# Layer-0 cross attention: an even plan of maxima and products over a step's slots, and other places for the wide weight loads

## The chip, the cores and the metric

The kernel runs on all 8 cores of one Trainium2 chip, in one launch. The metric is the device time in microseconds of the slowest core. Each core computes layer 0 for all eight sequences by itself; from the layer-2 attention on it works on its own sequence. In this text PE is TensorE, DVE is VectorE, ACT is ScalarE, POOL is GpSimd and SP is SyncE, whose queue issues all DMAs.

## The reference, cut to what matters

A decoder of four layers, each with self attention, cross attention and a feed-forward part. What the change touches is the cross attention of layer 0, over 8 sequences of 56 tokens with 16 heads of 8, against a context of 1500 tokens of width 128 for each sequence:

```python
def setup_inputs(...):   # x (8, 56, 128), ctx_1024 (8, 1500, 128)
    ...
x = x + _L0_attn_ref(_layernorm(x), ...)
x = x + _L0_xattn_ref(_layernorm(x, axis=-1), ctx_1024, L0_xattn_Wq, L0_xattn_Wkv, L0_xattn_Wout)
x = x + _L0_ffn_ref(_layernorm(x, axis=-1), ...)
```

Keys and values come from the context, queries and keys are turned by a rotary embedding, the scores get a softmax over the 1500 context tokens, and the heads' outputs go through a projection. The next part (called l0f in the kernel) is a self attention with 8 wide heads and a mixture of 8 experts; its weights are the wide loads.

## The kernel before, in words

One sequence of the eight is a slot. The attention runs as steps b = -1 to 8 (`steps0`). In step b the scores of slot b are computed (`has_d`), the maxima of slot b+1 (`has_c`), and keys and values are prepared for slot b+3 (`has_b`, so up to step 4). Step -1 is the head.

A step has 13 places m = 0 to 12, here called slots of the step where no confusion with a sequence can arise. The strings `X0_PLAN` (steps 0 to 8) and `X0_HEAD` (step -1) say which small pieces of work stand at which place, split by `|`; `X0_MAXIMA` and `HEAD_MAXIMA` say how many of the 12 maxima stand there. Each of the five engines walks the same plan in its own queue; `ACT_LATE` and `DVE_LATE` shift kinds of pieces to a later place on ACT and on DVE. All order between engines is by semaphores.

The kinds of pieces are:

- T: high and low fp16 halves of the transposed context CXT (ACT copies, POOL subtracts), three of 500 columns. K and R: keys and their turned twins, three fp16 matmuls each on PE, multiplied by the rotary factors on DVE, added on POOL after R. H: fp16 halves of the finished keys (ACT, then POOL). V: values, 12 matmuls each on PE, copied by ACT.
- G: the Gram matrix of a sequence's context, four pieces on PE, and N: its copy by ACT. `G_SLOT` gives the three steps (-1, 2, 5) that have one; the other slots' Gram matrices are made elsewhere.
- DG and SH: DVE turns the negated maxima into a diagonal, PE sums it into one row, ACT copies it into row 96 of the next slot's queries (`QUERY_STACKS`), so that the score matmul subtracts the maximum by itself. F: denominators and division for the slot before. Q: the rotation of the other slots' queries, in the head alone.

On PE a place m does, in this order: `score_unit(m)` (four matmuls into one of two score banks), products of the probabilities with the values (`pv_unit`), the maxima of this place (`max_unit`, one 500-column matmul into one of two banks, reduced by DVE at L1021), and the other pieces. At the first place of a step PE waits for `sh_copied`. ACT at place m does T and SH, then the exponential of score m (L965), then V, H and N. Products of probabilities trail the scores: the last two of a slot (10 and 11) come at places 0 and 1 of the next step (`LAG` is 2).

SP's queue in step b is: the context load `load_ctxt(b+4)` into CXT, once T of slot b+3 is done (L723); `keep_keys(b+3)` after H (L734), which writes the finished keys to DRAM; once all scores of step b are out, six small loads of queries (L805); three loads that bring the keys back into the place that scores used (`stack_keys`, L783); then `load_ctx` (L728), late context loads (L767) and, by the table `WIDE_LOADS`, a part of the next layer part's weights into WB (`load_wide`, L2344): the projections in step 0 (signal `proj_in`), the experts' weights in steps 1 and 6 and the output projection in step 8 (signal `big0_in`). The region of WB from `THIRD_CTXT` on also holds the third buffer of context halves and of stacked keys.

POOL splits the projections into halves in six pieces (`split_proj`, L1063 to L1065, from step 5), after it has seen `proj_in`. In l0f ACT and POOL split the experts (L1116, L1123, L1124); `split_expert_act` and the output projection wait for `big0_in`.

Ahead of the head, `x0_pe` normalises, projects queries, computes the first two pieces of G of slot 2, waits for its ctx load, multiplies the query rows out, and does the other two pieces of G. The order in SP's main block there is `stack_keys(0)`, `keep_keys(1)`, `load_ctx(2)`, `stack_keys(1)`.

`keep_clock(n, times)` issues matmuls whose result nobody reads.

Of the kernel before, what the change touches and what calls it, by code (L numbers as in the profile page):

```python
# [16 lines left out]
B, S, D = 8, 56, 128  # L17
# [52 lines left out]
for _name, _n in SMALL:  # L70
# [19 lines left out]
X0_PLAN = "G0|G1 T0|G2 T1|G3 T2|N0||K0 R0|DG0 K1|R1 SH0 V0|K2 R2 H0|V1 H1|V2 F0 H2|"  # L90

X0_HEAD = "T0 T1 T2|N0||K0 R0|H0|K1 R1|H1|K2 R2|Q0|DG0|SH0|Q1|H2"
HEAD_MAXIMA = (0, 2, 2, 2, 1, 1, 1, 1, 2, 0, 0, 0, 0)

X0_BANKS = {"F0": 2, "K0": 7, "R0": 2, "K1": 7, "R1": 1, "K2": 1, "R2": 2, "G0": 7,
            "G1": 7, "G2": 7, "G3": 7, "V0": 7, "V1": 1, "V2": 7, "SH0": 2}

ACT_LATE, DVE_LATE = {"V": 1, "H": 1, "R": 1}, {"F": 1, "T": 1}
MAX_BANKS, SCORE_BANKS = (0, 5), (3, 4)

X0_MAXIMA = (2, 2, 2, 1, 2, 2, 1, 0, 0, 0, 0, 0, 0)
LAG = 2
# [40 lines left out]
def build(nc, small, big0, big1, ctx, ctxt, mrow, mcol, rope, pads, out, scratch):  # L143
# [5 lines left out]
    with es:  # L149
# [629 lines left out]
        def stack_keys(sp, slot):  # L779
# [9 lines left out]
            0: (0, BAT["wo"], 0, "proj_in"),  # L789
            1: (BAT["w1"], THIRD_CTXT, BAT["w1"], "big0_in"),  # L790
            6: (THIRD_CTXT, NBIG, THIRD_CTXT, "big0_in"),
            8: (BAT["wo"], BAT["w1"], 0, "big0_in"),
        }
        BIG1_PARTS = [(1024, 4096), (4096, 6144), (6144, 8192), (8192, 10240), (10240, NBIG)]

        def x0_sp(sp):
# [10 lines left out]
            def step(b, has_d, has_c, has_b):  # L807
# [20 lines left out]
                if b in WIDE_LOADS:  # L828
                    load_wide(sp, b)
# [6 lines left out]
        def x0_pe(pe):  # L836
# [6 lines left out]
            for c in (0, 1):  # L843
                prep_pe(pe, "G", 2, c, 7, read)
# [9 lines left out]
            for c in (2, 3):  # L854
                prep_pe(pe, "G", 2, c, 7, read)

            def step(b, has_d, has_c, has_b):
# [23 lines left out]
                def score_unit(m):  # L881

                    need(pe, "e_ready", b * KJ + m + 1 - len(SCORE_BANKS))
# [33 lines left out]
                if has_d:  # L917
                    pe.wait_ge(sem("sh_copied"), b + 1)
                if b == 0:
                    pe.wait_ge(sem("x0_split"), 3)  # L920
                for m, (maxima, other) in enumerate(lead0(b)):
                    if has_d and m < KJ:
                        score_unit(m)

                    if m < LAG and b > 0:
                        pv_unit(b - 1, KJ - LAG + m)
                    elif LAG < m < KJ and has_d:
                        for k in ((0, 1) if m == LAG + 1 else (m - LAG,)):
                            pv_unit(b, k)
                    if has_c:  # L930
                        for c in maxima:
                            max_unit(c)
# [10 lines left out]
        def x0_act(act):  # L943
# [8 lines left out]
            def step(b, has_d, has_c, has_b):  # L952
                u1 = (b + 1) % 2
                for m, (maxima, other) in enumerate(lead0(b, ACT_LATE)):
                    for kind, c in other:
                        if kind == "T" and has_b:
                            prep_act(act, kind, b + 3, c, None)
                        if kind == "SH" and has_c:
# [1655 lines left out]
```

## Time and profile before

| | before |
|---|---|
| median of 3 runs | 641.81 us (640.86 to 642.43) |
| the profiled execution | 644.69 us |
| its slowest core, first to last instruction | 642.9 us |
| PE busy | 560.9 us (87%) |
| DVE busy | 346.0 us (54%) |
| ACT busy | 333.1 us (52%) |
| POOL busy | 206.8 us (32%) |
| chain that ended last, by engine | PE 50%, DVE 24%, ACT 9%, DMA 7% |

The cross attention of layer 0 lies between some 110 and 295 us on the slowest core. Busy shares are means over stages with different limits, so they only say where to look; what a stage is worth is read from its own stretch. In the timeline a row is an instruction or several alike that follow each other, with start, duration, engine, line, what it writes and reads, and in brackets how long the engine stood idle before it and what ended that. All matmuls have line L256, since one helper issues them; they are told apart by their tiles. WSO holds the weights of K, V and R; `R<-` or `WB<-` with 128x500 outputs are K and R, `WSO,R` with 128 columns is V, `QS,KS 97*125` is a score, `XC`, `SQ`, `RS` or `PX` with `VA` is a product, `KS,QS 96*128` a maximum.

### The profile page before, as it was taken

The numbers are of one execution on the slowest core, as the hardware profiler recorded it, in microseconds if no ns is written. First come the engines' busy times: TensorE is split into PE (matmuls) and PEld (weight loads), VectorE is DVE, ScalarE is ACT, GpSimd is POOL, SyncE is SP. The second block draws the span as 40 slices with busy tenths as digits, with TensorE's granted clock in tenths as the row PEclk, the third lists the DMA queues.
The fourth block names the chain that finished last, engine by engine and source line by source line (L and its number), as shares of the span: only waits on it lengthen the run. The fifth ranks groups of instructions, "written<-read, shape, count | busy, mean of one in ns | idle before, by whom it ended". The sixth has DMA issues, their size and how long they took to land.

```text
span 642.9 us, 14147 instructions; the slowest of 8 cores (623.6 to 642.9 us)
## 1 busy us (share of the span) xinstructions
PE 560.9 (87%) x5983; PEld 367.0 (57%) x5983; DVE 346.0 (54%) x672; ACT 333.1 (52%) x630; POOL 206.8 (32%) x168
## 2 busy tenths in 40 slices
PE   4979888578999999999979888997779889999897
PEld 2335665334666567677447554444657677566566
DVE  1488432176666775612477623664564563653563
ACT  2122444024645655564967625996437465277373
POOL 1593322053644557800209990000035710000000
PEclk8587789775999999999999876999899998899998
DMA  8610145515488653851000010001711615200000
GB/s 259 208 45 2 49 88 155 93 49 141 139 240 256 168 139 126 203 160 55 8 2 3 1 34 0 2 2 47 313 49 49 80 21 71 30 2 2 2 2 3
DMA packets 14244, 52.97 MB, mean 82 GB/s; under 512 B 4444, under 2 KB 4700, under 8 KB 12902
## 3 DMA queue, kind: packets, MB, share of 16 engines
q1 hardware_dynamic: 14182, 52.07, 30.3%
q8 instruction: 47, 0.77, 0.5%
q14 instruction: 15, 0.12, 0.1%
HBM read 44.18 MB, written 7.89 MB: 81 GB/s over the span
## 4 chain that ended last, share of the span: by engine, by line
PE 50%; DVE 24%; ACT 9%; DMA 7%; issue 5%; POOL 5%; SPq 0%; DVEq 0%; ACTq 0%; POOLq 0%
PE PS L256 49%; DMA R<-ctx 5%; DVE MX L1021 4%; DVE KS L704 2%; DVE MX L2156 2%; POOL WB L1123 2%; DMA W<-small 2%; POOL WB L1124 2%; ACT R L1374 1%; ACT R L1382 1%; DVE PX L534 1%; ACT RS L320 1%; DVE DG L1043 1%; ACT KS L1180 1%; DVE Z L555 1%
## 5 line engine op out<-in xcount | busy, mean ns | idle before, releaser
L1021 DVE TENSOR_REDUCE MX<-PS 128x1 f32<-128x500 f32 x96 | 60.3, 673 | 31.7 <-PE PS L256 31.2
L256 PE MATMUL PS<-IDH 128*128 128x256 f16 x504 | 69.6, 282 | 0.0
L256 PEld LDWEIGHTS PS<-IDH 128*128 128x128 f16 x504 | 50.1, 104 | 12.0 <-issue 3.0
L714 POOL TENSOR_TENSOR KS<-KS 128x500 f32<-128x500 f32 x24 | 29.8, 1240 | 81.1 <-DVE KS L704 81.1
L256 PEld LDWEIGHTS PS<-QS,KS 97*125 97x125 f16 (+1 forms) x480 | 45.3, 144 | 14.5 <-issue 3.5
L256 PE MATMUL PS<-QS,KS 97*125 97x112 f16 (+1 forms) x480 | 49.7, 228 | 0.7 <-ACT QS L960 0.7
L256 PE MATMUL PS<-KS,QS 96*128 96x500 f16 (+1 forms) x120 | 46.2, 416 | 4.5 <-DVE MX L1021 2.1
L256 PE MATMUL PS<-QS,WB 128*128 128x448 f16 (+1 forms) x240 | 46.4, 311 | 0.0
L1861 POOL TENSOR_SCALAR WB<-WB 128x512 f32<-128x512 f32 x8 | 12.6, 1579 | 101.5 <-ACT DG L1849 80.4
L256 PE MATMUL PS<-KS 56*64 56x56 f32 (+3 forms) x616 | 31.4, 237 | 9.5 <-DVE KS L1695 2.3
L256 PE MATMUL PS<-R 125*128 125x128 f32 (+2 forms) x202 | 32.6, 313 | 7.4 <-DMA R<-ctx 7.1
L256 PEld LDWEIGHTS PS<-KS 64*64 64x64 f32 (+3 forms) x616 | 28.9, 150 | 16.7 <-ACT KS L1405 5.0
L704 DVE TENSOR_TENSOR KS<-PS,KS 128x500 f32<-128x500 f32 x48 | 30.4, 669 | 13.7 <-PE PS L256 13.6
L256 PEld LDWEIGHTS PS<-R 125*128 125x128 f32 (+2 forms) x202 | 28.9, 218 | 13.3 <-issue 12.0
L256 PEld LDWEIGHTS PS<-QS,WB 128*128 128x128 f16 (+1 forms) x240 | 22.9, 116 | 20.5 <-issue 9.3
L2156 DVE TENSOR_REDUCE MX<-PS 128x1 f32<-128x500 f32 x48 | 30.3, 673 | 7.8 <-PE PS L256 7.6
L1123 POOL TENSOR_SCALAR WB<-WB 128x512 f32<-128x512 f32 x16 | 24.9, 1558 | 27.0 <-ACT WB L1116 27.0
L256 PE MATMUL PS<-R,WSO 128*128 128x500 f16 x126 | 33.2, 393 | 0.2 <-DVE R L1561 0.2
L693 ACT ACTIVATE R<-KS 128x500 f16<-128x500 f32 x24 | 14.9, 620 | 33.8 <-POOL KS L714 33.8
L717 POOL TENSOR_TENSOR R<-KS,R 128x500 f16<-128x500 f32 x24 | 27.1, 1139 | 9.3 <-ACT R L693 8.8
L1202 DVE TENSOR_TENSOR KS<-KS 128x448 f16<-128x448 f32 x32 | 19.4, 623 | 18.4 <-ACT KS L1180 18.4
L312 ACT ACTIVATE SQ<-PS 128x224 f32<-128x224 f32 (+1 forms) x27 | 8.6, 321 | 35.7 <-PE PS L256 35.5
(374 smaller groups left out, 1196.7 us busy)
## 6 DMA issues: line engine op xcount, KB each, us to landing
KS<-k_halves SPq DMA_DIRECT2D x26, 375.0 KB, 6.8
k_halves<-R SPq DMA_DIRECT2D x10, 750.0 KB, 3.9
R<-ctxt SPq DMA_DIRECT2D x9, 750.0 KB, 13.1
R<-ctx SPq DMA_DIRECT2D x8, 750.0 KB
WB<-big SPq DMA_DIRECT2D x4, 1024.0 KB, 13.7
WB<-big SPq DMA_DIRECT2D x2, 1536.0 KB, 9.9
W<-small SPq DMA_DIRECT2D x1, 2280.5 KB, 11.7
WB<-k_halves SPq DMA_DIRECT2D x6, 375.0 KB, 5.5
```

The lines of the kernel that those rows point to most:

```text
L256: return PE.matmul(out_, l, r, start=start, stop=stop, skip_group_check=skip)
L312: A.activation(part(name, SQ, h), centred(name, h), ACT.Square).then_inc(sem("square_ready"), 1)
L693: A.activation(KHL[:, 0, cut], KT[:, c, 0, :], ACT.Copy).then_inc(sem("k_high"), 1)
L704: V.tensor_tensor(KT[:, c, r, :], PS[:, n, 0:500], ROPE_K[:, r * SK + c * 500:r * SK + (c + 1) * 500], ALU.mult).then_inc(sem("k_free"), 1)
L714: G.tensor_tensor(KT[:, c, 0, :], KT[:, c, 0, :], KT[:, c, 1, :], ALU.add).then_inc(sem("k_whole"), 1)
L717: G.tensor_tensor(KHL[:, 1, cut], KT[:, c, 0, :], KHL[:, 0, cut], ALU.subtract).then_inc(sem("k_split"), 1)
L1021: V.tensor_reduce(MX[:, u1, c:c + 1], PS[:, MAX_BANKS[c % len(MAX_BANKS)], 0:500], AX.X, ALU.max).then_inc(sem("m_done"), 1)
L1123: link(pool, "pool_chain", G.tensor_scalar(raw, raw, SPLIT_GAIN, None, ALU.mult))
L1124: G.tensor_tensor(halves[:, 1], raw, halves[:, 0], ALU.subtract).then_inc(sem("proj_split"), 1)
L1202: V.tensor_tensor(HH[:, m % 4, 1, :], HW[:, m % 4, :], HH[:, m % 4, 0, :], ALU.subtract).then_inc(sem("l0f_low"), 1)
L1861: link(pool, "pool_chain", G.tensor_scalar(raw, raw, SPLIT_GAIN, None, ALU.mult))
L2156: V.tensor_reduce(MX[:, o, c:c + 1], PS[:, OWN_MAX_BANKS[c % 3], 0:500], AX.X, ALU.max).then_inc(sem("own_max"), 1)
```

## The change

X0_PLAN starts with K and R of a step and has V, F, DG, G and SH after them. T is no longer in it; in its place stands U, which is T for slot b+4 at places 9 to 11 (steps -1 to 3 only), in ACT's and POOL's queues. The maxima are one at most places and two at places 3 and 7, over places 0 to 9; the first of a place comes ahead of the score unit on PE. Products come in pairs at odd places. The wait for `sh_copied` stands in the first score unit, behind the first maximum. `ACT_LATE` no longer shifts R, `DVE_LATE` shifts F by 3. G of slot 2 moves from the preamble into the head, and clock-keeping matmuls stand in its place. The banks are dealt out anew. V0 on ACT gets one more wait (`p_ready` of the slot before).

Of the wide loads, the projections' goes from step 0 to step 4; the experts' two parts of steps 1 and 6 become one load (4 MB) after the cross attention, when x is ready; `big0_in` counts to 32 instead of 48. `stack_keys(1)` comes before `load_ctx(2)`.

```diff
--- before.py
+++ after.py
@@ -87,18 +87,18 @@
 Q_HALF, K_HALF = (0, 0, 1), (0, 1, 0)
 STACK0, SHIFTROW = 3 * R0, 96
 
-X0_PLAN = "G0|G1 T0|G2 T1|G3 T2|N0||K0 R0|DG0 K1|R1 SH0 V0|K2 R2 H0|V1 H1|V2 F0 H2|"
-
-X0_HEAD = "T0 T1 T2|N0||K0 R0|H0|K1 R1|H1|K2 R2|Q0|DG0|SH0|Q1|H2"
-HEAD_MAXIMA = (0, 2, 2, 2, 1, 1, 1, 1, 2, 0, 0, 0, 0)
-
-X0_BANKS = {"F0": 2, "K0": 7, "R0": 2, "K1": 7, "R1": 1, "K2": 1, "R2": 2, "G0": 7,
-            "G1": 7, "G2": 7, "G3": 7, "V0": 7, "V1": 1, "V2": 7, "SH0": 2}
-
-ACT_LATE, DVE_LATE = {"V": 1, "H": 1, "R": 1}, {"F": 1, "T": 1}
+X0_PLAN = "K0|R0|K1|R1|K2 H0|R2|V0 H1|V1|V2 H2|F0 U0|DG0 G0 G1 U1|G2 G3 U2|SH0 N0"
+
+X0_HEAD = "T0 T1 T2|||K0|R0|K1|R1 H0|K2|R2 H1|Q0|G0 G1 G2 G3|DG0 N0|SH0 H2|Q1 U0 U1 U2"
+HEAD_MAXIMA = (0, 2, 2, 1, 1, 1, 1, 1, 1, 2, 0, 0, 0, 0)
+
+X0_BANKS = {"F0": 1, "K0": 7, "R0": 1, "K1": 2, "R1": 7, "K2": 1, "R2": 2, "G0": 7,
+            "G1": 7, "G2": 7, "G3": 7, "V0": 7, "V1": 1, "V2": 2, "SH0": 2}
+
+ACT_LATE, DVE_LATE = {"V": 1, "H": 1}, {"F": 3}
 MAX_BANKS, SCORE_BANKS = (0, 5), (3, 4)
 
-X0_MAXIMA = (2, 2, 2, 1, 2, 2, 1, 0, 0, 0, 0, 0, 0)
+X0_MAXIMA = (1, 1, 1, 2, 1, 1, 1, 2, 1, 1, 0, 0, 0)
 LAG = 2
 
 
@@ -786,10 +786,9 @@
 
 
         WIDE_LOADS = {
-            0: (0, BAT["wo"], 0, "proj_in"),
-            1: (BAT["w1"], THIRD_CTXT, BAT["w1"], "big0_in"),
-            6: (THIRD_CTXT, NBIG, THIRD_CTXT, "big0_in"),
+            4: (0, BAT["wo"], 0, "proj_in"),
             8: (BAT["wo"], BAT["w1"], 0, "big0_in"),
+            9: (BAT["w1"], NBIG, BAT["w1"], "big0_in"),
         }
         BIG1_PARTS = [(1024, 4096), (4096, 6144), (6144, 8192), (8192, 10240), (10240, NBIG)]
 
@@ -825,7 +824,7 @@
                     load_late(sp, 5)
                 if b in (6, 7):
                     load_late(sp, b)
-                if b in WIDE_LOADS:
+                if b in WIDE_LOADS and b <= B:
                     load_wide(sp, b)
 
             steps0(step)
@@ -840,8 +839,7 @@
                 mm(PS[:, QUERY_BANKS[n][0], cols], w("l0x_q"), Y[:, cols]).then_inc(sem("x0_ends"), 1)
                 mm(PS[:, QUERY_BANKS[n][1], cols], w("l0x_qr"), Y[:, cols]).then_inc(sem("x0_ends"), 1)
             read = {0: ("x0_split", 2), 1: ("q_stacked", 2), 2: ("q_stacked", 2), 5: ("x0_split", 1), 7: ("g_copied", 2)}
-            for c in (0, 1):
-                prep_pe(pe, "G", 2, c, 7, read)
+            keep_clock(5, 6)
             pe.wait_ge(sem("rest_in"), 16)
             pe.wait_ge(sem("x0_split"), 2)
             for g in range(G0):
@@ -851,8 +849,7 @@
                         last = mm(PS[r0:r1, 1 + g // 2, at_:at_ + 2 * S], QUERY_ROWS[:, rows_ + r0:rows_ + r1],
                                   QH[:, x, 0:2 * S])
             last.then_inc(sem("x0_ends"), 1)
-            for c in (2, 3):
-                prep_pe(pe, "G", 2, c, 7, read)
+            keep_clock(5, 4)
 
             def step(b, has_d, has_c, has_b):
                 u, u1 = b % 2, (b + 1) % 2
@@ -880,6 +877,10 @@
 
                 def score_unit(m):
 
+                    if m == 0:
+                        pe.wait_ge(sem("sh_copied"), b + 1)
+                    if m == 0 and b == 0:
+                        pe.wait_ge(sem("x0_split"), 3)
                     need(pe, "e_ready", b * KJ + m + 1 - len(SCORE_BANKS))
                     for g in range(G0):
                         last = mm(PS[0:KP, SCORE_BANKS[m % 2], g * 112:(g + 1) * 112].rearrange("p (h t) -> p h t", h=2),
@@ -914,21 +915,21 @@
                     mm(PS[:, n, 0:500], qs0(b + 1)[0:STACK0, g, :, :],
                        ks0(b + 1, STACK0)[:, g, third * 500:(third + 1) * 500]).then_inc(sem("m_ready"), 1)
 
-                if has_d:
-                    pe.wait_ge(sem("sh_copied"), b + 1)
-                if b == 0:
-                    pe.wait_ge(sem("x0_split"), 3)
                 for m, (maxima, other) in enumerate(lead0(b)):
+                    if has_c:
+                        for c in maxima[:1]:
+                            max_unit(c)
                     if has_d and m < KJ:
                         score_unit(m)
 
-                    if m < LAG and b > 0:
-                        pv_unit(b - 1, KJ - LAG + m)
-                    elif LAG < m < KJ and has_d:
-                        for k in ((0, 1) if m == LAG + 1 else (m - LAG,)):
+                    if m == 1 and b > 0:
+                        for k in (KJ - 2, KJ - 1):
+                            pv_unit(b - 1, k)
+                    elif m % 2 and m > 1 and has_d:
+                        for k in (m - 3, m - 2):
                             pv_unit(b, k)
                     if has_c:
-                        for c in maxima:
+                        for c in maxima[1:]:
                             max_unit(c)
                     for kind, c in other:
                         if {"V": has_c and has_d, "F": b > 0, "K": has_b, "R": has_b, "G": b in G_SLOT, "SH": has_c}.get(kind, False):
@@ -955,6 +956,8 @@
                     for kind, c in other:
                         if kind == "T" and has_b:
                             prep_act(act, kind, b + 3, c, None)
+                        if kind == "U" and has_b and b < B - 4:
+                            prep_act(act, "T", b + 4, c, None)
                         if kind == "SH" and has_c:
                             act.wait_ge(sem("sh_ready"), b + 2)
                             A.activation(QUERY_STACKS[(b + 1) % 3][SHIFTROW:SHIFTROW + 1], PS[SHIFTROW:SHIFTROW + 1, bank0(kind, c), :],
@@ -966,6 +969,8 @@
                                      ).then_inc(sem("e_ready"), 1)
                     for kind, c in other:
                         if kind == "V" and has_c and has_d:
+                            if c == 0:
+                                need(act, "p_ready", b * KJ)
                             prep_act(act, kind, b + 1, c, bank0(kind, c))
                         if kind == "H" and has_b:
                             prep_act(act, kind, b + 3, c, bank0(kind, c))
@@ -1071,6 +1076,8 @@
                     for kind, c in other:
                         if kind in ("T", "R", "H") and has_b:
                             prep_pool(pool, kind, b + 3, c)
+                        if kind == "U" and has_b and b < B - 4:
+                            prep_pool(pool, "T", b + 4, c)
                     if m in (4, 10):
                         for n in range(6):
                             if PROJ_SPLITS[n] == (b, m):
@@ -1108,7 +1115,7 @@
 
         def split_expert_act(act, i):
 
-            act.wait_ge(sem("big0_in"), 48)
+            act.wait_ge(sem("big0_in"), 32)
             if i >= 4:
                 act.wait_ge(sem("proj_split"), 6 + i - 3)
             else:
@@ -1347,7 +1354,7 @@
                                   PT[:, b % 2, g * 128 + 64 * h:g * 128 + 64 * h + S])
                 last.then_inc(sem("l0f_o"), 1)
             pe.wait_ge(sem("l0f_oc"), B)
-            pe.wait_ge(sem("big0_in"), 48)
+            pe.wait_ge(sem("big0_in"), 32)
             for g in range(8):
                 last = mm(bank(2), WB[:, g * 128:(g + 1) * 128], OA[:, g, :], g == 0, g == 7)
             last.then_inc(sem("l0f_proj"), 1)
@@ -2333,14 +2340,12 @@
         def load_wide(sp, b):
 
             first, end, place, signal = WIDE_LOADS[b]
-            if b < 1:
-                sp.wait_ge(*x_is(1))
             if place == 0 and first:
 
                 sp.wait_ge(sem("proj_split"), 6)
             if end == NBIG:
 
-                sp.wait_ge(sem("s_ready"), b * KJ)
+                sp.wait_ge(*x_is(2))
             sp.dma_start(WB[:, place:place + end - first], big0[:, first:end]).then_inc(sem(signal), 16)
 
         @block.sync
@@ -2367,11 +2372,11 @@
             sp.wait_ge(sem("scratch_out"), 16)
             stack_keys(sp, 0)
             keep_keys(sp, 1)
+            stack_keys(sp, 1)
             load_ctx(sp, 2)
-            stack_keys(sp, 1)
             x0_sp(sp)
 
-            sp.wait_ge(*x_is(2))
+            load_wide(sp, 9)
             sp.wait_ge(sem("late_g"), 1)
             sp.dma_start(CXO, ctxt[0]).then_inc(sem("own_ctx_in"), 16)
```

## Rows read from the trace of the kernel before

**Rows 1.** The page's first line

```profile
span 642.9 us, 14147 instructions; the slowest of 8 cores (623.6 to 642.9 us)
```

**Rows 2.** Busy time by stretch: us and instructions of each engine, granted clock, DMA share, GB/s

```profile
148.30:171.50 23.20, 22.92 (x305) 14.34 (x307) 13.73 (x21) 11.50 (x23) 10.10 (x9) 0.72 0.61 160
171.50:189.90 18.40, 17.48 (x310) 11.34 (x310) 13.42 (x23) 11.17 (x24) 10.32 (x10) 1.00 0.77 226
189.90:210.90 21.00, 20.44 (x341) 14.80 (x341) 13.94 (x23) 11.50 (x25) 10.41 (x10) 1.00 0.77 231
210.90:229.80 18.90, 17.98 (x317) 11.80 (x316) 13.84 (x23) 11.32 (x24) 10.35 (x10) 1.00 0.57 147
...
248.70:265.40 16.70, 15.88 (x317) 12.82 (x319) 8.92 (x16) 8.72 (x19) 16.09 (x15) 1.00 0.57 153
265.40:281.70 16.30, 14.24 (x305) 10.28 (x301) 9.11 (x18) 8.43 (x16) 5.26 (x6) 1.00 0.85 210
```

**Rows 3.** Timeline of PE before and at the head

```profile
122.43 2.90 PE L256 MATMUL PS<-R 125*128 125x128 f32 x12 [6.40 <-DMA R<-ctx]
...
125.26 3.59 PE L256 MATMUL PS<-QH,W 128*64 128x112 f16 x16
...
131.50 1.04 PE L256 MATMUL PS<-KS,QS 96*128 96x500 f16 x2
```

**Rows 4.** Timeline of PE in step 3

```profile
220.13 0.81 PE L256 MATMUL PS<-R,WSO 128*128 128x500 f16 x3
...
220.78 0.39 PE L256 MATMUL PS<-QS,KS 97*125 97x112 f16 x4
...
226.21 0.91 PE L256 MATMUL PS<-WSO,R 128*125 128x128 f16 x12
226.95 0.39 PE L256 MATMUL PS<-QS,KS 97*125 97x112 f16 x4
227.27 0.39 PE L256 MATMUL PS<-SQ,VA 125*17 125x56 f32 x16
227.59 0.91 PE L256 MATMUL PS<-WSO,R 128*125 128x128 f16 x12
```

**Rows 5.** Timeline of ACT in step 3

```profile
227.38 0.54 ACT L965 ACTIVATE PX<-PS 125x448 f32<-125x448 f32 x1 [0.33 <-PE PS L256]
...
227.82 0.59 ACT L689 ACTIVATE VA<-PS 125x512 f32<-125x512 f32 x1
...
228.29 0.62 ACT L693 ACTIVATE R<-KS 128x500 f16<-128x500 f32 x1
```

**Rows 6.** Timeline of DVE in steps 3 and 5

```profile
220.50 1.76 DVE L1043 TENSOR_TENSOR DG<-IDH,MM 128x512 f16<-128x512 f16 x1
...
259.13 0.69 DVE L1043 TENSOR_TENSOR DG<-IDH,MM 128x512 f16<-128x512 f16 x1
```

**Rows 7.** Timeline of SP, after the head and in step 3

```profile
147.71 0.64 SPq L811 DMA_DIRECT2D q_halves<-QH  x1
...
155.67 0.39 SPq L723 DMA_DIRECT2D R<-ctxt  x1
...
212.31 0.33 SPq L734 DMA_DIRECT2D k_halves<-R  x1
...
218.36 0.42 SPq L723 DMA_DIRECT2D R<-ctxt  x1
```

**Rows 8.** DMA issues of three stretches, last number us to landing: at 155.67, 218.36, 87.18

```profile
R<-ctxt SPq DMA_DIRECT2D x1, 750.0 KB, 15.0
...
R<-ctxt SPq DMA_DIRECT2D x1, 750.0 KB, 9.7
...
R<-ctxt SPq DMA_DIRECT2D x1, 750.0 KB, 18.2
```

**Rows 9.** DMA issues of the whole span, and instructions of line L1116

```profile
WB<-big SPq DMA_DIRECT2D x1, 2250.0 KB, 13.9
...
L1116 ACT ACTIVATE WB<-WB x16: 613/615/630, 337.5 to 372.9; 128x512 f16<-128x512 f32 x16
```

## What the change is expected to do

> **What bounds the kernel now.** I read the spans first: the cores take 623.6 to 642.9 us, core 1 the longest [rows 1], and the time of a run is that core's. Then I cut the layer-0 cross attention into its steps, from the first exponential of a step to the first of the next. Step 0 takes 23.2 us with a granted clock of 0.72, steps 1, 2, 3 take 18.4, 21.0 and 18.9 us at full clock (step 4's row is step 3's again), steps 5 and 6 take 16.7 and 16.3 [rows 2]. In step 3 PE is busy 17.98 of 18.9 us and DVE 13.84, but a busy PE overlaps its own ends, so I price PE by start to start. Before the head PE stands 6.40 us for the ctx load of slot 2, from 116.0 us, and the first maximum of the head starts only at 131.5 [rows 3].
>
> Prices on PE at full clock [rows 4]: one K or R unit of three matmuls 0.65 us (220.13 to 220.78), a V unit 0.74, a score unit 0.32, a product unit 0.32. A maximum's 500-column matmul is a third of a K unit, 0.22. A step with preparation is then 6x0.65 + 3x0.74 + 12x0.32 + 12x0.32 + 12x0.22 + 0.6 for F and SH = 17.0 us, in a step of 18.9. The other 1.9 is waiting, mostly in the five slots that hold two maxima: two reductions on DVE come to 1.3 us there (0.65 each by its busy time, about 12 of them in 13.84), PE's share of such a slot only to 1.1. In step 6 there is no K or R, PE's sum is 13.1 and the step 16.3 [rows 2]: 3.2 of waiting.
>
> **The change, part by part.** *Preamble.* G of slot 2 leaves it, and with it the wait of 6.40 us and two blocks of matmuls (2.9 us the first) [rows 3]. Six clock-keeping matmuls (some 0.7) come before the 16 query-row matmuls, which took 3.59 us [rows 3] at half clock and should take 1.8 to 3.6. With ACT's copies (0.9) the first maximum starts at 119.5 to 121.3 instead of 131.5: 10 to 12 us earlier on core 1.
>
> *Head.* 18 DVE units of 0.6, two rotations and DG bring SH to some 14 us after the first maximum; G of slot 2 now lies in that time (2.9 or, at half clock, 5.8 us). Its ctx load goes out behind stack_keys(1), some 7 us later than before; the maxima and K/R ahead of G cover that, and without the cover it would cost as much. New on ACT are three U (T of slot 3) in front of step 0's first exponential, 1.6 us, and on POOL three more of about 1.1, the first of which K0 of step 0 waits for. The head takes 17.5 us to that exponential where it took 16.8: 0.7 lost.
>
> *Step 0.* From here the ctxt load for slot 4 decides. U0 stands on ACT in front of exponential 9, and behind it are all later exponentials, V2, H2 and SH. Before, the load went out 8.0 us after the query halves (147.71 to 155.67 [rows 7]) and landed after 15.0 [rows 8]. The halves are ready 16 us after the new head's start, 135.7; so the load goes out at 143.7 to 144.3 and lands near 159.2. From U0 to SH ACT has 3 U, 3 exponentials, V2 and H2: at 0.44 per exponential and 0.47 to 0.52 for the others [rows 5] that is 3.9 us, then 0.6 for SH's copy, so step 1's first exponential comes at 164.2. Before: 171.5. That is 7.3 earlier, 5.0 with a head at half clock. I take 7.0. A half-clock stretch in step 0, as before, is hidden: its first nine slots then end at about 158.
>
> *Steps 1 to 3.* The maxima are one or two to a slot over ten slots and products go in pairs, so DVE's two-in-a-slot wait goes (reductions and K/R units come to 9 units of 0.6 over the first six slots' 8.6 us). Late next is ACT. Score 8 starts on PE 12.4 us into the step; behind its exponential ACT has four exponentials, V1, V2, H2 and three U, 4.8 us, then SH (0.6), and the next step's first score waits for that: 12.4 + 0.4 + 4.8 + 0.6, less 0.2 for the maximum that stands ahead = 18.0 us. Second, a loop over SP: from U0 to H2 on ACT and POOL 3.3 us, from keep_keys to the ctxt load 6.05 us (212.31 to 218.36 [rows 7]), landing 9.7 [rows 8]: 19.05 us from one U0 to the next. Nothing shows this loop with the T so near behind its load; below by the lone landing it would not bind, above the row of 15.0 us stands, worth 5.3 more a step. I take 9.7, because the wide loads that shared the queue in steps 1 and 2 are gone. Walked through, step 1 is 19.0 (+0.6), step 2 with G in slots 10 and 11 is 19.9 (-1.1), step 3 18.3 (-0.6).
>
> *Steps 4 to 6.* Step 4 has no U: PE's 16.4 (products in pairs are cheaper) and 0.5 for SH's round trip make 16.9 (-2.0). Step 5 has V and G: 16.0 (-0.7). Step 6: PE needs 12.3 to 13.1 and 0.6 for SH: 13.5 (-2.8). Step 7 I price at nothing; paired products could give 0.8.
> DG took 1.76 us at 220.50 beside POOL's addition and 0.69 at 259.13 [rows 6]. By the Trainium skill, "SBUF — State Buffer", the shared port pair: a VectorE operation with two SBUF inputs and a GpSimd one that reads SBUF lock each other out for a whole instruction, which fits these two rows; as POOL's six splits now fall into steps 6 and 7, step 6 would be 14.3 by it if POOL is always first, 13.3 if never. I keep 13.5 from the rows.
>
> *Wide loads.* The one moved to step 4 goes out behind its key loads, about 6 us into step 5, and POOL's splits, some 20 us (POOL is busy 16.1 in step 5, 5.3 in step 6 [rows 2]), start near the start of step 6 and end 22 us into it; layer 0's next use is 33 us into it. On SP the wait for the sixth split holds wide load 8 and all behind it; the x-ready wait comes later anyway. The last load, 4 MB after the attention, takes 14 to 26 us (2.25 MB took 13.9 [rows 9]) and holds the own-context load behind it, and POOL's cast of that. The first expert split is at 337.5 [rows 9], over 40 us after: zero. Without that cover it would be up to 26.
>
> **Sum.** -7.0 + 0.6 - 1.1 - 0.6 - 2.0 - 0.7 - 2.8 = -13.6 us. The profiled execution was 644.69 us (span 642.9), so 631.1 there, and its 2.9 over the median of 641.81 stays: 628.2 by the median. The other cores end up to 19.3 us earlier [rows 1]; a core that gains less than core 1 would have to gain 13.6 less its lead to matter, so I let core 1 stand for all. I say 628.
>
> **Rivals.** *Forecast:* 628, from 621 (all waits at their low ends, paired products, step 7) to 633. Chance 0.60.
> *The T loads become the bound.* With ctxt landings of L the loop is 9.35 + L for three steps; at L = 12.5, between the two rows, they take 65.6 instead of 57.2, so 636.5. For: ACT has no slack in front of exponential 9. Against: 9.7 in the step without a wide load [rows 8]. Chance 0.14. The Trainium skill, "DMA: Bandwidth & Descriptors", rules for kernel authors, says to issue early and wait late; this change takes the wait nearer to its load (12 us behind it before, 9.4 now), so the rule speaks against it, and by it this rival's 636.5 would be the time.
> *The same, slower than before.* At L = 18.2, the landing of the load of 87.18 us [rows 8], three steps are 82.7: +25.5, 653. It decides from L = 14.2, where nothing is left of the gain. Chance 0.06.
> *Only the preamble pays.* ACT's queue and SH's round trip eat all of the steps' gain: -7.0, 635. For: ACT's tail already gives 18.0. Against: steps 4 to 6 have no U. Chance 0.11.
> *The head gives nothing* (the change doesn't do what it says there): ctx of slot 2 lands too late for G, or the SP chain is later, step 1 starts when it did: -6.6, 635. Chance 0.07. Something else, no gain: 0.02.
>
> **Range and chances.** 619 to 638: below it only a head and a step 0 that both stay at full clock, above it the loads. A measurement of this kernel can tell about 0.3% from no change, 1.9 us: faster 0.88, same 0.05, slower 0.07.
>
> **What would show it.** The first maximum near 119.5 on core 1, no wait for ctx there; ACT waiting for ctxt in step 0 (some 8 us if the clock is full) and hardly in steps 1 to 3; steps of 18 to 19, 19.9, 18.3, 16.9, 16.0, 13.5; PE waiting for ACT's SH copy at step ends. Wrong: ctxt landings over 12 us in steps 1 to 3, PE waiting at the maxima still, the first expert split held by big0, or another core 5 us over core 1.

## The result: 10 us faster, where 13.6 were forecast

| | before | after |
|---|---|---|
| median | 642.12 us (640.86 to 647.87, 4 runs) | 632.93 us (629.71 to 635.79, 4 runs) |
| ratio, 95% interval | | 0.9843 (0.9806 to 0.9881) |
| profiled execution | 644.69 us | 629.71 us |
| spans of the cores | 623.6 to 642.9 us, core 1 longest | 617.2 to 627.7 us, core 7 longest |

The gain is 9.2 us by the medians and 10 by the ratio. The two profiled executions are 15.0 us apart, and part of that is luck: the one of before lay 2.6 us over its median, the one of after is the shortest of its four.

The page of after, its first line and PE's row with the other engines' (busy us, share of the span, instructions):

```profile
span 627.7 us, 14171 instructions; the slowest of 8 cores (617.2 to 627.7 us)
...
PE 542.5 (86%) x5993; PEld 361.4 (58%) x5993; DVE 341.5 (54%) x672; ACT 332.8 (53%) x630; POOL 207.7 (33%) x168
```

ACT and POOL are as busy as before and DVE nearly so; PE has 18 us less, but its busy time counts slow matmuls for longer, so no work need have gone. I cut the attention of core 7 as in [rows 2]: steps 0 to 7, with busy us and instructions of PE, PE's weight loads, DVE, ACT and POOL, then granted clock, DMA share and GB/s.

```profile
132.00:159.60 27.60, 19.56 (x276) 12.87 (x277) 12.38 (x20) 11.41 (x22) 12.04 (x11) 0.75 0.56 146
159.60:180.30 20.70, 17.59 (x317) 12.20 (x315) 12.95 (x23) 11.32 (x23) 10.23 (x10) 0.91 0.50 132
180.30:201.70 21.40, 20.29 (x340) 15.01 (x339) 13.04 (x23) 11.67 (x23) 11.78 (x11) 0.93 0.56 146
201.70:222.50 20.80, 17.66 (x317) 12.82 (x315) 12.96 (x23) 11.41 (x22) 8.88 (x8) 0.92 0.45 115
222.50:238.80 16.30, 15.74 (x316) 11.38 (x315) 12.95 (x23) 9.89 (x19) 8.59 (x8) 1.00 0.55 146
238.80:255.70 16.90, 15.25 (x322) 12.56 (x321) 9.62 (x17) 8.65 (x17) 0.00 (x0) 1.00 0.75 222
255.70:268.60 12.90, 11.92 (x299) 9.67 (x298) 9.11 (x16) 8.26 (x16) 12.06 (x11) 1.00 0.33 134
268.60:275.40 6.80, 6.80 (x242) 5.76 (x242) 1.00 (x3) 5.38 (x12) 6.49 (x7) 1.00 0.19 72
```

Read the clock column. Before, steps 1 to 3 had 1.00 [rows 2]; now they have 0.91 to 0.93 and are longer, though PE has no more to do. Steps 4 to 7 have 1.00 on this core and are short (five others have 2.6 to 5.8 us of half clock in step 4 or 5).

The parts of the profiled executions say where the time went (us; steps from the first exponential of one to the first of the next, step 7 to the last exponential):

| | mean of 8 cores, before | after | change | core 1, change |
|---|---|---|---|---|
| up to PE's last query projection | 111.2 | 109.4 | -1.8 | -4.2 |
| from there to the first maximum | 13.2 | 4.4 | -8.8 | -11.6 |
| head | 16.2 | 17.5 | +1.3 | -0.4 |
| step 0 | 23.0 | 26.9 | +3.9 | +4.4 |
| steps 1 to 3 | 58.4 | 60.3 | +1.9 | +0.2 |
| steps 4 to 7 | 59.5 | 53.9 | -5.6 | -6.3 |
| behind the last exponential | 353.0 | 351.4 | -1.6 | -2.3 |
| span | 634.5 | 623.8 | -10.8 | -20.1 |

The five rows from the second to the sixth are what the change was meant to touch: added up before rounding, 7.4 us in the mean and 13.6 on core 1. The first row is how these two executions fell out: up to there the profiles of the runs below have means of 109.2 to 112.7 us with the new preamble and 111.0 to 112.1 with the old one. Behind the last exponential they have (experiment 10 left out) 350.9 to 352.6 us with the wide loads moved and 353.2 with them in place, so a part of that row may belong to the change. Of steps 1 to 7, 10.3 us are at half clock in the mean, where there were 0.2.

**The preamble and step 0.** PE's timeline on core 7; in brackets idle time and what ended it:

```profile
115.62 0.60 PE L256 MATMUL PS<-KS,QS 96*128 96x500 f16 x2
...
125.30 2.84 PE L256 MATMUL PS<-R 125*128 125x128 f32 x24
```

The first maximum is at 115.62 (127.87 on this core before), and the wait for ctx [rows 3] is gone: G, ten microseconds later, waits for nothing. From the last query projection to the first maximum every core now takes 4.4 us, where they took 8.8 to 15.9. Then SP's queue, the landing of the ctxt load from its issue, and ACT and PE at the end of step 0:

```profile
138.36 0.40 SPq L728 DMA_DIRECT2D R<-ctx  x1
138.80 0.41 SPq L723 DMA_DIRECT2D R<-ctxt  x1
```

```profile
R<-ctxt SPq DMA_DIRECT2D x1, 750.0 KB, 15.5
```

```profile
154.33 0.62 ACT L685 ACTIVATE R<-R 128x500 f16<-128x500 f32 x1 [6.22 <-DMA R<-ctxt]
...
155.44 0.67 PE L256 MATMUL PS<-QS,KS 97*125 97x112 f16 x4 [4.18 <-ACT SQ L968]
...
158.93 0.67 PE L256 MATMUL PS<-QS,KS 97*125 97x112 f16 x4 [0.98 <-ACT QS L963]
```

The load lands 15.5 us after its issue, ACT has stood 6.22 us for it in front of an exponential, and PE 4.18 us for that exponential. The step ends as forecast, and on a load that shares its way with the ctx load issued 0.4 us ahead. Behind these waits PE is at half clock, and on this core it stays so into step 1, which begins at 159.6 (the columns are those of the table of steps above):

```profile
152.60:159.60 7.00, 3.18 (x43) 1.97 (x44) 0.68 (x1) 4.52 (x9) 3.14 (x3) 0.51 0.22 88
159.60:162.95 3.35, 3.35 (x43) 1.87 (x41) 1.26 (x2) 1.09 (x2) 1.26 (x2) 0.50 0.40 96
```

Before, the long half-clock stretch of step 0 lay at its start; now one lies at its end too, and 2.7 to 5.8 us of it fall in step 1 on every core.

**Steps 2 and 3.** PE's timeline at the end of step 1, core 7:

```profile
177.53 0.38 PE L256 MATMUL PS<-KS,QS 96*128 96x500 f16 x1
179.77 0.47 PE L256 MATMUL PS<-QS,WB 97*125 97x112 f16 x4 [1.87 <-ACT QS L963]
180.05 1.45 PE L256 MATMUL PS<-WB,WSO 128*128 128x500 f16 x3
181.29 0.62 PE L256 MATMUL PS<-KS,QS 96*128 96x500 f16 x1
```

PE stands 1.87 us for ACT's copy of SH, and the K unit behind it takes 1.24 us to the next start, where 0.65 is the price at full clock [rows 4]: the clock has fallen to half (1.2 GHz of 2.4) and stays there for some 3 us. The same wait stands at the end of step 3; behind 10 of these 16 waits (two on each core, 1.6 to 1.9 us) the granted clock falls, behind 6 it does not. The Trainium skill, "TensorE: Matmul & The Clock Gate", section "HAM oscillation — how this bites in real kernels", tells of a kernel whose matmuls come in bursts between waits for a DMA, so that each burst starts at the low clock; the trace shows the same in kind, behind a shorter wait and one for another engine's copy, and not every time. In step 3 another kind of gap does the same:

```profile
211.32 0.28 PE L256 MATMUL PS<-XC,VA 125*17 125x56 f32 x4
213.17 0.33 PE L256 MATMUL PS<-XC,VA 125*17 125x56 f32 x10 [1.57 <-issue]
...
213.90 1.25 PE L256 MATMUL PS<-WSO,R 128*125 128x128 f16 x12
214.94 0.63 PE L256 MATMUL PS<-KS,QS 96*128 96x500 f16 x1
```

Here PE stands 1.57 us in the middle of a group of 16 matmuls, with nothing in the profile to wait for. The clock falls during the V unit at 213.90, and what stands behind it is at half. Such gaps come to 0.8 to 4.3 us on a core in steps 1 to 7 (0.6 to 1.5 before, all from step 5 on).

### The profile page after: what moved, and what is told of

Read it like the earlier page. It is cut to its first block, busy times and chain, and to the rows that moved or that the text cites. A ratio compares the mean times of both kernels' runs of the same rounds, so it can differ in the third digit from the quotient of the medians.

```text
span 627.7 us, 14171 instructions; the slowest of 8 cores (617.2 to 627.7 us)
## 1 busy us (share of the span) xinstructions
PE 542.5 (86%) x5993; PEld 361.4 (58%) x5993; DVE 341.5 (54%) x672; ACT 332.8 (53%) x630; POOL 207.7 (33%) x168
## 4 chain that ended last, share of the span: by engine, by line
PE 49%; DVE 20%; ACT 12%; DMA 8%; POOL 6%; issue 5%; SPq 0%; ACTq 0%; DVEq 0%; POOLq 0%
PE PS L256 48%; POOL WB L1130 3%; DMA R<-ctxt 2%; DMA R<-ctx 2%; DVE MX L2163 2%; POOL WB L1131 2%; DMA W<-small 2%; DVE MX L1026 1%; ACT R L1381 1%; ACT R L1389 1%; ACT RS L320 1%; DVE KS L704 1%; DMA k_halves<-R 1%; ACT KS L1187 1%; DVE PX L534 1%
## 5 line engine op out<-in xcount | busy, mean ns | idle before, releaser
L1026 DVE TENSOR_REDUCE MX<-PS 128x1 f32<-128x500 f32 x96 | 63.4, 673 | 38.5 <-PE PS L256 38.0
L256 PE MATMUL PS<-IDH 128*128 128x256 f16 x514 | 71.1, 282 | 0.0
L256 PEld LDWEIGHTS PS<-IDH 128*128 128x128 f16 x514 | 51.0, 104 | 12.7 <-issue 3.7
L704 DVE TENSOR_TENSOR KS<-PS,KS 128x500 f32<-128x500 f32 x48 | 31.8, 671 | 21.1 <-PE PS L256 21.1
L256 PE MATMUL PS<-R,WSO 128*128 128x500 f16 x126 | 38.4, 428 | 2.8 <-POOL R L711 2.6
L256 PE MATMUL PS<-KS 56*64 56x56 f32 (+3 forms) x616 | 29.9, 234 | 11.1 <-ACT KS L1412 3.8
L256 PEld LDWEIGHTS PS<-KS 64*64 64x64 f32 (+3 forms) x616 | 27.4, 147 | 17.8 <-ACT KS L1412 7.0
L2163 DVE TENSOR_REDUCE MX<-PS 128x1 f32<-128x500 f32 x48 | 30.3, 672 | 7.8 <-PE PS L256 7.7
L1130 POOL TENSOR_SCALAR WB<-WB 128x512 f32<-128x512 f32 x16 | 24.9, 1559 | 21.2 <-ACT WB L1123 21.2
L256 PE MATMUL PS<-R 125*128 125x128 f32 (+2 forms) x202 | 29.0, 294 | 0.7 <-DMA R<-ctx 0.7
L1209 DVE TENSOR_TENSOR KS<-KS 128x448 f16<-128x448 f32 x32 | 19.4, 623 | 18.4 <-ACT KS L1187 18.4
L256 PEld LDWEIGHTS PS<-R 125*128 125x128 f32 (+2 forms) x202 | 25.2, 199 | 5.5 <-issue 5.1
```

The costliest lines, as they stand in the source:

```text
L256: return PE.matmul(out_, l, r, start=start, stop=stop, skip_group_check=skip)
L704: V.tensor_tensor(KT[:, c, r, :], PS[:, n, 0:500], ROPE_K[:, r * SK + c * 500:r * SK + (c + 1) * 500], ALU.mult).then_inc(sem("k_free"), 1)
L1026: V.tensor_reduce(MX[:, u1, c:c + 1], PS[:, MAX_BANKS[c % len(MAX_BANKS)], 0:500], AX.X, ALU.max).then_inc(sem("m_done"), 1)
L1130: link(pool, "pool_chain", G.tensor_scalar(raw, raw, SPLIT_GAIN, None, ALU.mult))
L1209: V.tensor_tensor(HH[:, m % 4, 1, :], HW[:, m % 4, :], HH[:, m % 4, 0, :], ALU.subtract).then_inc(sem("l0f_low"), 1)
L2163: V.tensor_reduce(MX[:, o, c:c + 1], PS[:, OWN_MAX_BANKS[c % 3], 0:500], AX.X, ALU.max).then_inc(sem("own_max"), 1)
```

## The experiments

Ratios are to the kernel before on the same chip. The changed kernel again was 636.36 us beside 647.91: 0.9822 (0.9762 to 0.9883), the first result once more.

**1. The preamble alone put back.** G of slot 2 and its load stand where they stood, all else is as changed (in this and the other diffs `...` stands for lines left out).

```diff
-X0_HEAD = "T0 T1 T2|||K0|R0|K1|R1 H0|K2|R2 H1|Q0|G0 G1 G2 G3|DG0 N0|SH0 H2|Q1 U0 U1 U2"
+X0_HEAD = "T0 T1 T2|N0||K0|R0|K1|R1 H0|K2|R2 H1|Q0||DG0|SH0 H2|Q1 U0 U1 U2"
...
-            keep_clock(5, 6)
+            for c in (0, 1):
+                prep_pe(pe, "G", 2, c, 7, read)
...
-            keep_clock(5, 4)
+            for c in (2, 3):
+                prep_pe(pe, "G", 2, c, 7, read)
...
+            load_ctx(sp, 2)
             stack_keys(sp, 1)
-            load_ctx(sp, 2)
```

> The changed kernel with G of slot 2 and its ctx wait back ahead of the head, and that load again ahead of stack_keys(1). Theory (the preamble's wait is a real gain and everything behind it shifts): 8 to 11 us more than the changed kernel, 641 to 644. Rival (the ctx wait is only moved, and SP's chain to the ctxt load of slot 4 decides when step 1 starts): 0 to 3 us more, 633 to 636.

Measured: 644.5 us, 0.9974 (0.9933 to 1.0015), 8.1 us over the changed kernel measured beside it. The wait is back, here on core 4, which had stood 2.82 us in the profile of before:

```profile
117.92 2.90 PE L256 MATMUL PS<-R 125*128 125x128 f32 x12 [5.73 <-DMA R<-ctx]
```

So most of the gain hangs on the preamble, and the new plan of the steps nets little as it stands: beside the kernel before, steps 4 to 7 are 5.1 us shorter in the mean of the cores and step 0 is 3.2 us longer.

**2. The wide loads put back,** with the waits and counts that go with them.

```diff
-            4: (0, BAT["wo"], 0, "proj_in"),
+            0: (0, BAT["wo"], 0, "proj_in"),
+            1: (BAT["w1"], THIRD_CTXT, BAT["w1"], "big0_in"),
+            6: (THIRD_CTXT, NBIG, THIRD_CTXT, "big0_in"),
             8: (BAT["wo"], BAT["w1"], 0, "big0_in"),
-            9: (BAT["w1"], NBIG, BAT["w1"], "big0_in"),
...
```

> The changed kernel with the wide loads at their old places (steps 0, 1, 6 and 8). If the loop over SP and the ctxt load sets steps 1 and 2 (9.35 us plus the landing), landings grow from 9.5 or 10.5 to 13 or 14 us and these steps to 22.5 to 23.5 each: 3 to 5 us more than the changed kernel. If ACT's queue and a half-clock PE set them, and the load still arrives ahead of U0: within 1 us of it.

Measured: 646.33 us, 0.9953 (0.9915 to 0.9991), 10.0 us over the changed kernel. That is more than expected. In the profile cores 0, 1, 4 and 5 are at half clock for 45 to 56 us of steps 1 to 7, the other four for 16 to 26. On these four steps 1 to 7 take 123.9 us in the mean, 9.7 more than the mean as changed, so the cost does not hang on the clock of the first four. The ctxt loads of steps 1 and 2 land after 12.7 to 14.2 us, and these steps take 21.4 to 25.5 us. And step 6, in which the load of 2.25 MB is in flight, takes 15.7 to 20.3 us where the changed kernel takes 12.9. PE's longest waits there on core 6:

```profile
PE PS L256 <- issue: 4.0, 1, 4.0
PE PS L256 <- ACT QS L964: 0.7, 1, 0.7
```

A gap of 4.0 us with no releaser, beside a large load. The kernel before has the same load in its step 6 and no such gap over 1.2 us, so the load alone does not make it.

**3. The wide loads moved alone, in the kernel before** (the same table and signals as changed; the plan is the old one).

> The kernel before with nothing changed but the places of the wide loads. T waited 2.2 us in all for its load in steps 1 to 3, so by the theory 0 to 2 us less than before, 640 to 642. If the wide loads are what the change earns: 6 to 9 us less.

Measured: 650.27 us, 1.0019 (0.9978 to 1.006): no gain. In the old order ACT waits for ctxt in steps 0 to 3 only 2.2 us in all on core 1, so earlier landings had little to give; POOL now waits some 17 us for the moved load before its first split. The ctxt loads of steps 1 and 2 land after 7.6 to 9.8 us (12.3 to 13.9 before), and ACT hardly waits for them; yet on the two cores that keep the full clock steps 1 to 7 take 117.5 us, where the kernel before has 118.0 in the mean. The other six show half clock that no cause was found for: cores 0 to 3 for some 34 us of steps 1 to 7, cores 5 and 7 for 17 and 19 us of step 6, which takes 20.5 and 22.0 us there. The move is worth nothing alone and 10 us under the new plan, whose T stand nearer to their load.

**4. Maxima in the old uneven row.**

```diff
-X0_MAXIMA = (1, 1, 1, 2, 1, 1, 1, 2, 1, 1, 0, 0, 0)
+X0_MAXIMA = (2, 2, 2, 1, 2, 2, 1, 0, 0, 0, 0, 0, 0)
```

> The changed kernel with the maxima dealt out as before (2, 2, 2, 1, 2, 2, 1). Theory (DVE's two in a place held PE): step 6 from 12.9 to about 15.5 us, step 4 about 1 longer, steps 1 to 3 hardly, as ACT's end of the step hides it: 3 to 6 us more than the changed kernel, ratio 0.987 to 0.992. Rival (the pairs of products and the bank order earn the gain): within 1 us, 0.982 to 0.985.

Measured: 639.62 us, 0.9933 (0.9893 to 0.9974). Steps 4, 5 and 6 on core 7:

```profile
228.50:246.70 18.20, 17.57 (x317) 11.83 (x316) 13.23 (x23) 9.79 (x20) 8.53 (x8) 0.91 0.49 127
246.70:265.40 18.70, 15.70 (x322) 12.49 (x321) 9.26 (x17) 8.74 (x17) 1.40 (x1) 1.00 0.72 217
265.40:279.40 14.00, 12.44 (x299) 9.62 (x298) 8.99 (x16) 8.39 (x16) 13.39 (x13) 1.00 0.33 132
```

Beside the rows of core 7 as changed these steps are 1.9, 1.8 and 1.1 us longer; step 4 has a half-clock stretch in it here, and on two cores without one takes 17.0, which leaves 0.7 for the row. Step 6 fell from 16.3 to 14.0 with the old row already, so of its 3.4 us the pairs of products and the other order of pieces and banks gave two thirds. I had expected 15.5. Over the cores steps 1 to 7 take 118.8 us in the mean, 4.5 more than as changed.

**5. The clock kept up** by matmuls that nobody reads, in front of the score that waits for SH, in step 0's wait and at slot 3's first K.

```diff
+                if (kind, slot, c) == ("K", 3, 0):
+                    keep_clock(7, 20)
...
+                    if m == 0 and b in (1, 2, 4):
+                        need(pe, *read[7])
+                        keep_clock(7, 14)
+                    if m == 11 and b == 0:
+                        need(pe, *read[7])
+                        keep_clock(7, 30)
```

> The changed kernel with matmuls that nobody reads where PE idles: 20 ahead of K0 of step 0, 30 ahead of score 11 of step 0, 14 ahead of the first score of steps 1, 2 and 4. If the half-clock stretches of 7 to 13 us per core in steps 1 to 7 (there were none before) are what steps 1 to 3 took over the forecast: steps 1 to 3 shorten by 1 to 1.5 us each, 3 to 5 us less than the changed kernel, ratio to before 0.975 to 0.979. If ACT's queue alone sets these steps: no gain, up to 2 us more, 0.983 to 0.987.

Measured: 628.8 us, 0.9733 (0.9678 to 0.9789), below the changed kernel's first interval and 0.9 points under its second ratio. Steps 1, 2 and 3 of core 0, first as changed, then with the clock kept:

```profile
154.40:174.30 19.90, 17.25 (x316) 12.10 (x315) 12.96 (x23) 11.27 (x23) 10.12 (x10) 0.93 0.52 134
174.30:194.90 20.60, 20.13 (x340) 14.95 (x339) 12.96 (x23) 11.60 (x24) 11.81 (x11) 0.92 0.55 154
194.90:212.80 17.90, 16.03 (x316) 11.59 (x315) 12.96 (x23) 11.31 (x23) 9.22 (x9) 0.97 0.53 141
```

```profile
157.40:175.40 18.00, 17.66 (x332) 12.80 (x330) 12.96 (x23) 11.35 (x23) 8.96 (x8) 0.99 0.51 134
175.40:194.40 19.00, 18.53 (x340) 14.17 (x339) 12.95 (x23) 11.65 (x24) 11.15 (x11) 1.00 0.60 162
194.40:212.10 17.70, 17.30 (x330) 12.72 (x329) 12.95 (x23) 11.35 (x22) 9.59 (x9) 1.00 0.56 138
```

18.0, 19.0 and 17.7 us, where the prediction walked to 19.0, 19.9 and 18.3. Over the cores steps 1 to 7 take 108.1 us in the mean after 114.3, and 0.5 us of them are at half clock after 10.3. The gaps without a releaser stay, 13.0 us over all eight cores in steps 1 to 3 after 15.5, but the clock falls on two cores only. About 3 us are given back ahead of step 1: step 0, where 50 of the extra matmuls stand, is 1.4 us longer, and the cores came to the head 1.4 us later with nothing changed there.

**6. No ctxt loads for slots 4 to 7.** Their keys and values are then computed from an older slot's context.

```diff
-                if c == 0:
+                if c == 0 and slot < 4:
                     act.wait_ge(sem("ctxt_in"), 16 * (slot + 1))
...
-                    if 0 <= b < B - 4:
-                        load_ctxt(sp, b + 4)
```

> The changed kernel without the ctxt loads of slots 4 to 7 (T reads the context that lies there, so keys and values of these slots are wrong). Theory (the 6.2 us that ACT waits for a landing in step 0 are on the path, and the traffic of these loads delays PE's own instruction fetches in steps 1 to 3): 7 to 10 us less than the changed kernel, ratio 0.968 to 0.973, and gaps of PE without a releaser under 0.5 us in steps 1 to 3. Rival (the POOL and SP chain behind it is as long): 0 to 3 us less, 0.978 to 0.983.

Measured: 623.79 us, 0.9694 (0.9636 to 0.9753). Step 0 takes 19.7 to 21.2 us where it took 25.7 to 27.9. The gaps without a releaser in steps 1 to 3 come to 2.7 us over all eight cores, where they were 15.5, and to at most 1.0 us on one; the waits of 1.9 us for SH's copy at the ends of steps 1 and 3 stay, and half clock is still there, 8.8 us a core in steps 1 to 7. So the first load costs step 0 six to seven microseconds, and the gaps go with the loads.

**7. ctx of slot 3 loaded two steps later**, so that the first ctxt load has the way to itself.

```diff
+                    if b == 1:
+                        load_ctx(sp, 3)
-                if b in (-1, 3):
-                    load_ctx(sp, 3 if b < 0 else 4)
+                if b == 3:
+                    load_ctx(sp, 4)
```

> The changed kernel with the ctx load of slot 3 (750 KB) behind the ctxt load of slot 5 in step 1 instead of ahead of that of slot 4 in step 0. Theory (ACT's wait in step 0 is the time that the ctxt load of slot 4 spends behind other traffic, 15.5 us): it lands in about 10 us, step 0 loses 4 to 5 of its 27.5 us, 3 to 5 us less than the changed kernel, ratio 0.975 to 0.979. Rival (the other waits of step 0, for POOL and for a half-clock PE, take its place): 0 to 2 us less, 0.980 to 0.984.

Measured: 626.12 us, 0.9743 (0.9693 to 0.9792). The landing on core 6:

```profile
R<-ctxt SPq DMA_DIRECT2D x1, 750.0 KB, 8.0
```

8.0 us, and 8.0 to 10.5 over the cores, where it was 14.4 to 15.5; step 0 takes 19.7 to 22.3. The Trainium skill, "DMA: Bandwidth & Descriptors", section "Issuing engines are not separate DMA queues", says that all DMAs run on the same 16 engines and interleave; these landings with and without the ctx load ahead agree, for two loads of one queue.

**8. The T moved instead of the load.** U0 to U2 stand one place later.

```diff
-... |V2 H2|F0 U0|DG0 G0 G1 U1|G2 G3 U2|SH0 N0"
+... |V2 H2|F0|DG0 G0 G1 U0|G2 G3 U1|SH0 U2 N0"
```

> The changed kernel with the three U one place later, the last behind SH. Theory (ACT's queue ahead of SH's copy sets steps 1 to 3, by 4.8 us of work behind exponential 8): one U less ahead of SH, 0.5 us for each of three steps, and exponential 9 of step 0 no longer behind the load: 2 to 4 us less, ratio 0.977 to 0.981. Rival (POOL's halves for the next K0 then come late, or the loop over SP): 0 to 2 us more, 0.984 to 0.987.

Measured: 631.54 us, 0.9801 (0.9731 to 0.987): not told apart from the changed kernel. Step 0 takes 24 to 25.6 us.

**9. The two together (5 and 7),** with 10 instead of 30 in step 0's wait.

> The last one with clock-keeping matmuls: 20 ahead of K0 of step 0, 10 ahead of score 11 of step 0, 14 ahead of the first score of steps 1, 2 and 4. Theory (wait for the load and clock are separate costs): the gains add, 9 to 12 us less than the changed kernel, ratio 0.966 to 0.970. If a shorter wait in step 0 already keeps the clock: no more than clock-keeping alone, 0.973.

Measured: 624.62 us, 0.9702 (0.9654 to 0.975), the lowest of the kernels with the whole computation: 3% under the kernel before, 1.2 to 1.4% under the changed one by its two ratios. Its interval overlaps those of experiments 5 and 7, so the sum of the two is not shown to beat either. The first exponential of step 1 comes at 152.5 us in the mean, steps 1 to 7 take 110.6. The parts add only partly: with the first load early, gaps without a releaser (0.6 to 3.3 us a core) still drop the clock on four cores for 3.4 to 6.8 us.

**10. With 8 as well.**

> Later ctx load of slot 3, U one place later, and clock-keeping matmuls (20, 8, and 10 a step). Theory (each term of its own): another 1 to 3 us less than with the two, ratio 0.962 to 0.968, steps 1 and 3 at 17 to 17.5 us. Rival (POOL's halves and SP's chain then bound the steps): no less than with the two.

Measured: 628.95 us, 0.972 (0.9672 to 0.9767). No gain from the third part is seen.

## Why the prediction was partly right

**The preamble: right.** The ctx wait went, and from the last query projection to the first maximum core 1 gained 11.6 us, where 10 to 12 were said. Its first maximum came at 115.8, where 119.5 to 121.3 was said, but 4.2 us of that lie ahead of the change:

```profile
115.78 0.60 PE L256 MATMUL PS<-KS,QS 96*128 96x500 f16 x2
```

G cost nothing in the head, which took 16.4 us on cores 1 and 7, not 17.5; on four cores, with 6.8 us of half clock around its start, it took 18.2 to 18.4. Experiment 1 gives the preamble 8.1 us of the whole.

**Step 0: right in its end.** A ctxt load sets it: landing 15.5 us (said: 15.0), 6.2 us of ACT's wait (said: some 8), 5.3 us from the landing to step 1's first exponential (said: 5.0). From the last query projection to there core 1 gained 7.5 us, where 7.0 were said. The cause of the long landing was not looked for: the ctx load ahead of it (experiment 7). And "A half-clock stretch in step 0, as before, is hidden" failed: on core 7 it reached 3.3 us into step 1.

**The first failed step: "Walked through, step 1 is 19.0 (+0.6), step 2 with G in slots 10 and 11 is 19.9 (-1.1), step 3 18.3 (-0.6)".** Core 7 took 20.7, 21.4 and 20.8, core 1 20.1, 20.6 and 17.9; in the mean the three took 60.3 us where 57.2 were walked. The walk was made with prices at full clock, and the same text had PE wait for SH's copy at each step's end, without asking what the clock does behind such a wait. In the mean 4.0 us of step 1 are at half clock, 3.0 of step 2 and 1.1 of step 3. With the clock kept the three take 18.2, 19.4 and 18.6 us in the mean, so the walk holds within 1.0 us in all (experiment 5). The SP loop did not bind: landings of 10.5, 9.5 and 9.7 us in steps 1 to 3 on core 7, and no wait of ACT for ctxt there; core 3 alone had one, of 1.9 us.

**The second: "So I let core 1 stand for all".** On core 1 the parts that the change touches gave 13.6 us, the very sum that was forecast for it; that it agrees to the decimal is luck, as the terms were -7.5 for -7.0 up to step 1, +0.2 for -1.1 in steps 1 to 3 and -6.3 for -5.5 behind. The rest of its 20.1 us lies outside the change. In the mean of the cores the same parts gave 7.4: -3.7, +1.9 and -5.6. Core 1's old stretch from the last query projection to the first maximum was the longest of all, 15.9 us where the mean is 13.2. Core 4's was the shortest, 8.8 us; these parts gave it 0.2 us, and as it came to them 5.7 us later and made up only 3.5 behind them, it ended 1.9 us later. The sign that the prediction named for this, another core 5 us over core 1, all but came: core 7 ended 4.9 us after it.

**"Its 2.9 over the median of 641.81 stays": wrong.** The profiled execution after is 3.2 us under its median.

**Steps 4 to 7: right in sum,** -5.6 us in the mean where -5.5 were said. They took 16.3, 16.9, 12.9 and 6.8 on core 7, where 16.9, 16.0, 13.5 and no change (7.5) were said. Step 5 is the exception, 17.1 in the mean after 16.8; it took 15.8 on core 1, which has no gap in it. DG took 0.69 us in steps 1 to 5 and, beside POOL's splits, 0.86 in step 6:

```profile
248.98 0.69 DVE L1048 TENSOR_TENSOR DG<-IDH,MM 128x512 f16<-128x512 f16 x1
265.87 0.86 DVE L1048 TENSOR_TENSOR DG<-IDH,MM 128x512 f16<-128x512 f16 x1
```

Here DG's instruction met one of POOL's and took 0.17 us more. By the Trainium skill, "SBUF — State Buffer", section "Who interferes with whom", a VectorE operation with two inputs in SBUF contends with a GpSimd one that reads SBUF, and the one that issues first holds the ports for its whole instruction; the trace agrees in kind, but with POOL first at every DG the forecast was 14.3 us for step 6, and it took 12.9.

**Wide loads at nothing: right for the late ones.** The experts' first split runs at 322.7 us, 47 us behind the attention, and waits for no load:

```profile
L1123 ACT ACTIVATE WB<-WB x16: 612/615/630, 322.7 to 358.2; 128x512 f16<-128x512 f32 x16
```

But leaving the loads in their old places would have cost 10 us (experiment 2): the prediction put this down only as a shorter landing.

**The rivals.** "The T loads become the bound" did not come with these loads; experiment 2 shows ACT waiting for ctxt in step 2 on every core, 1.9 to 5.5 us, with landings of 13.0 to 14.2 us. "Only the preamble pays" (635) is near the median, but not for its reason: steps 4 to 7 did gain 5.6 us in the mean, and steps 1 to 3 lost a third of it again.

## What to carry to other kernels

When a change takes waits out of an engine that was always busy, ask what the waits that remain do to TensorE's clock, and price the stretch behind each one at half clock as well. When the cores differ by a wait that the change removes, price it on the rows of all of them, not on the slowest alone. Compare two executions part by part: what lies ahead of the change moved core 1 by 4.2 us and core 4 by 5.7. A load waited for soon after its issue is worth looking up with what was issued just ahead of it: moving that away brought its landing from some 15 us to 8 to 10.5.

## What was not expected of the hardware

- A wait of 1.6 to 1.9 us of PE at the ends of steps 1 and 3 was followed by 3.4 to 6.8 us at 1.2 GHz in 10 of 16 cases; before, steps 1 to 3 ran at full clock but for 1.2 us on core 3. In all there are 7.5 to 13.0 us of half clock on a core in steps 1 to 7.
- PE stands still for 0.3 to 4.5 us in the middle of a group of matmuls, with nothing in the profile that it waits for. In twelve of the traces (all but that of experiment 10) there are 186 such gaps over 0.3 us in steps 1 to 7, and every one ends 1.2 to 1.7 us after a packet of 16 KB has come in on instruction queue q8, where there is one in 7 to 8 us. For the gap that ends at 213.17 on core 7 it is the one that starts at 210.78 and takes 1.06 us; in the window from 210.7 to 211 us:

```profile
q8 instruction: 1, 0.02, 22.0%
```

By this timing PE stands for instructions that come late. Why they come late stays open. The gaps of steps 1 to 3 go with the ctxt loads (experiment 6), but the kernel before moved more data in these steps (226, 231 and 147 GB/s [rows 2], after 132, 146 and 115 on core 7) and has not one such gap there.
